# Rows for the sums over d: brought by 16 transfers a tile, or turned on TensorE

## The edit

From tile 1 on `turn_x` is gone. Sixteen transfers a tile, eight for each half, take the first 39 columns of eight samples from `thrice_sb` to `apart_sb` with sample and dimension on the partitions, and `spread_fields` reads `apart_sb`, not `work_ps`. They stand in SyncE's order ahead of the source transfers of each half. The tripling of the next tile's rows waits for them. Tile 0 keeps its two turnings; the first moves into its first layer-1 chunk. In tile 1 the four lots of tile 2 move from slots 0 to 3 of chunk 1 to slots 2 and 3 of chunk 1 and slots 1 and 2 of chunk 2, and the tripling of tile 2's rows moves from chunk 0 to chunk 1 on ScalarE. Ahead of chunk 1 the order changes: the context matmuls (`given`) are split around the second look-up, VectorE copies two of the first four lots, and `sum_d(0)` goes ahead of `layer1(1, 0)`.

```diff
@@ -118,6 +118,7 @@
         source_sb = sb("source_sb", [128, 2, SOURCES, COLS // 2])
+        apart_sb = sb("apart_sb", [128, CHUNKS * GROUPS, F])
         spread = sb("spread", [128, CHUNKS * GROUPS, 2, FO])
@@ -234,7 +236,9 @@
         def lot_slot(t, c, slot):
-            return slot if 1 <= t < TILES - 1 and c == 1 else None
+            if t == 1:
+                return {(1, 2): 0, (1, 3): 1, (2, 1): 2, (2, 2): 3}.get((c, slot))
+            return slot if 1 < t < TILES - 1 and c == 1 else None
...
         def _(sp):
@@ -276,6 +280,14 @@
                     bring_source(t, h, SOURCES, g, LAST[g])
+            def bring_apart(t, h):
+                sp.wait_ge(rows_tripled, 2 * (t + 1))
+                sp.wait_ge(spread_ready, 2 * (t - 1) + h + 1)
+                for g in range(2 * GROUPS * h, 2 * GROUPS * (h + 1)):
+                    sp.dma_start(apart_sb[:, g, :], thrice_sb[8 * g:8 * (g + 1), :, 0:F])\
+                      .then_inc(apart_loaded[h], 16)
             def load_first_ids(t):
@@ -304,10 +316,14 @@
                     load_hot_ids(t + 1)
+                if t >= 1:
+                    bring_apart(t, 0)
                 if t < HOT_EARLY:
...
                     bring_sources(t, 0)
+                if t >= 1:
+                    bring_apart(t, 1)
                 bring_sources(t, 1)
@@ -355,13 +371,19 @@
+            def last_rows_brought(t):
+                act.wait_ge(turned, LOTS * t)
+                for h in range(2):
+                    if t >= 2:
+                        act.wait_ge(apart_loaded[h], 16 * 2 * GROUPS * (t - 1))
             def triple_rows(t, half):
...
                     act.wait_ge(hot_summed, hot_count(t))
-                    if t >= 1:
-                        act.wait_ge(turned, LOTS * t)
+                    last_rows_brought(t)
                 dims = slice(D // 2 * half, D // 2 * (half + 1))
@@ -394,7 +416,8 @@
                     act.wait_ge(multiplied, STEPS * CHUNKS * (t - 1))
-                    act.wait_ge(x_turned, 2 * (t - 1))
+                    if t == 2:
+                        act.wait_ge(x_turned, 2)
                 to = x_sb[t % 2][:, :].rearrange("p (b d) -> p b d", d=D)[:, :, LOT * lot:LOT * (lot + 1)]
@@ -459,11 +482,12 @@
             act.wait_ge(ctx_loaded, 16 * 3)
-            for m in range(M1 // 128):
+            copy_given(0)
+            triple_part(0, False)
+            for m in range(1, M1 // 128):
                 copy_given(m)
-            triple_part(0, False)
             triple_part(0, True)
-            for lot in range(LOTS):
+            for lot in range(0, LOTS, 2):
                 copy_lot(0, lot, first_turned_ps[lot])
@@ -492,6 +516,9 @@
                         copy_y(t - 1)
+                if t == 1 and c == 1:
+                    triple_part(t + 1, False)
+                    triple_part(t + 1, True)
                 for slot in (1, 2):
@@ -505,10 +532,7 @@
                     relu_m1(t - 1)
-                if c == 0 and HOT_EARLY <= t + 1 < SPLIT_TILES:
-                    triple_part(t + 1, False)
-                    triple_part(t + 1, True)
-                elif c == 0 and SPLIT_TILES <= t + 1 < TILES:
+                if c == 0 and SPLIT_TILES <= t + 1 < TILES:
                     triple_rows(t + 1, 0)
@@ -555,12 +579,17 @@
             def spread_fields(m):
-                dve.wait_ge(x_turned, m + 1)
-                if m >= 2:
+                if m < 2:
+                    dve.wait_ge(x_turned, m + 1)
+                else:
+                    dve.wait_ge(apart_loaded[m % 2], 16 * 2 * GROUPS * (m // 2))
                     dve.wait_ge(gram_ready, 2 * m - 2)
...
                 shape = [128, many, 2, F]
-                x = work_ps[:, 0:many * F].rearrange("p (g o f) -> p g o f", g=many, o=1)
+                if m < 2:
+                    x = work_ps[:, 0:many * F].rearrange("p (g o f) -> p g o f", g=many, o=1)
+                else:
+                    x = apart_sb[:, many * (m % 2):many * (m % 2 + 1), :].rearrange("p g (o f) -> p g o f", o=1)
                 mask = own_sb[:, :].rearrange("p (g s f) -> p g s f", g=1, f=1)
@@ -613,12 +642,14 @@
-            def first_eight(t):
+            def first_near_is_one(t):
                 dve.wait_ge(first_ids_loaded[t], 16)
-                digits(t, t + 1, 4 * t + 1)
+                digits(t, t + 1, (1, 2)[t])
                 near_is_one(first_near[t], 0, HOT, DEEP8, 2 * t + 1)
                 near_is_one(first_near[t], HOT, HOT_FIRST, DEEP10, 2 * t + 2)
-                dve.wait_ge(hot_pick_ready, 4 * t + 1)
+            def first_eight(t):
+                dve.wait_ge(hot_pick_ready, (1, 2)[t])
                 for i in range(len(HOT_GROUPS)):
@@ -632,29 +663,37 @@
             dve.wait_ge(numbers_loaded, 16)
+            first_near_is_one(0)
             first_eight(0)
+            first_near_is_one(1)
             first_ten(0)
...
             dve.tensor_tensor(w0_sb[:, :, :], w0ab_sb, w0ba_sb, ALU.add).then_inc(w0_ready, 1)
+            for lot in range(1, LOTS, 2):
+                dve.wait_ge(turned, lot + 1)
+                dve.tensor_copy(x_sb[0][:, :].rearrange("p (b d) -> p b d", d=D)[:, :, LOT * lot:LOT * (lot + 1)],
+                                first_turned_ps[lot][0:ROWS, :].rearrange("p (d b) -> p b d", d=LOT))\
+                   .then_inc(turned_copied, 1)
+            multiply(0, range(STEPS))
             dve.wait_ge(own_loaded, 16)
-            multiply(0, range(STEPS))
+            spread_fields(0)
             for n in range(CHUNKS * TILES):
...
                     multiply(n + 1, (0, 1))
-                if c % 2 == 0:
+                if c % 2 == 0 and n >= 1:
                     spread_fields(n // 2)
@@ -697,6 +736,9 @@
                                          stop=(k == NP - 1))
+                    if k == 4:
+                        pe.wait_ge(selected_copied, SOURCES)
+                        turn_x(0)
                 last.then_inc(h1t_ready, 1)
             def select_source(t, j):
@@ -834,10 +876,11 @@
             pe.wait_ge(ctx_loaded, 16 * 3)
-            for m in range(M1 // 128):
-                given(m)
+            given(0)
             first_eight(1)
             first_ten(1)
+            for m in range(1, M1 // 128):
+                given(m)
             pe.wait_ge(ident_loaded, 16)
@@ -853,23 +896,19 @@
                 hot, lots = hot_slots(t, c), [lot_slot(t, c, slot) for slot in range(LOTS)]
-                if n >= 1:
+                if n == 1:
+                    sum_d(0)
+                    layer1(1, 0)
+                elif n >= 2:
                     layer1(n, 0)
                     sum_d(n - 1)
-                if c % 2 == 0:
-                    if n >= 1:
-                        pe.wait_ge(spread_ready, n // 2)
-                    if c == 2 and lot_slot(t, 1, LOTS - 1) is not None:
-                        pe.wait_ge(turned_copied, LOTS * (t + 2))
-                    if c == 0 and t < HOT_EARLY:
-                        pe.wait_ge(selected_copied, SOURCES * (t + 1))
-                    turn_x(n // 2)
+                if n == 2:
+                    pe.wait_ge(spread_ready, 1)
+                    turn_x(1)
+                if n == CHUNKS:
+                    pe.wait_ge(selected_copied, SOURCES * 2)
                 if lots[0] is not None:
-                    if hot_slots(t, c - 1):
-                        pe.wait_ge(hot_picked, hot_count(t + 1))
-                    if lots[0] >= 1:
-                        pe.wait_ge(turned_copied, LOTS * (t + 1) + lots[0])
-                    pe.wait_ge(spread_ready, n // 2 + 1)
+                    pe.wait_ge(hot_picked, hot_count(t + 1))
                     turn_lot(t + 1, lots[0], work_ps)
@@ -890,15 +929,15 @@
                             pe.wait_ge(hot_made, 2 * HOT_EARLY + t)
-                            pe.wait_ge(spread_ready, n // 2 + 1)
+                            pe.wait_ge(turned_copied, LOTS * (t + 1))
                         else:
...
                     if lots[slot] is not None:
-                        if lots[slot] >= 1:
+                        if lots[slot] == 0:
+                            pe.wait_ge(hot_picked, hot_count(t + 1))
+                        else:
                             pe.wait_ge(turned_copied, LOTS * (t + 1) + lots[slot])
-                        else:
-                            pe.wait_ge(spread_ready, n // 2 + 1)
                         turn_lot(t + 1, lots[slot], work_ps)
```

More of the change, by code:

```diff
@@ L198, in build @@
         x_turned = sem("x_turned")
+        apart_loaded = [sem(f"apart_loaded{h}") for h in range(2)]
         spread_ready = sem("spread_ready")
@@ L634, in first_ten @@
                                       ALU.subtract).then_inc(hot_within, 1)
-                    dve.wait_ge(hot_within, 4 * t + 2 + i)
+                    dve.wait_ge(hot_within, 3 * t + 3 + i)
                     one = within10[:, t, mine].rearrange("p (f k) -> p f k", k=1)
@@ L640, in first_ten @@
```

(4 more changed lines are left out.)

## The computation

```python
e = jnp.stack([tbl_0[ids[:, 0]], ..., tbl_38[ids[:, 38]]], axis=1)   # 1024 x 39 x 16, float32
x0 = h = e
for W in (W0, W1):
    Wr = W[:, :, 0].reshape(Hout, 39, Hk)
    h = jnp.einsum('bfd,bqd,hfq->bhd', x0, h, Wr)
    outs.append(h)
z = jnp.sum(jnp.concatenate(outs, axis=1), axis=2)                    # 1024 x 256
h = jnp.maximum(jnp.concatenate([z, dense_ctx], axis=1) @ W_top1 + b_top1, 0.0)
h = jnp.maximum(h @ W_top2 + b_top2, 0.0)
y = h @ W_top3
```

## Baseline

| | before |
|---|---|
| time, median of 3 | 437.9 us (436.78 to 438.57) |
| profiled execution: its time, its span | 437.83 us, 436.0 us |
| TensorE matmul busy | 417.6 us (96%) |
| TensorE matmul busy from 203 to 251 us | 48.00 of 48.00 us |
| VectorE, ScalarE, GpSimd busy | 193.1, 142.8, 243.3 us |
| mean granted TensorE clock | 0.977 |
| chain that ended last, by engine | PE 74%, POOL 18% |

### Profiler output for the unedited kernel

The page is one execution under the profiler, slowest core; times in us unless marked ns, Lnnn a source line. Parts: engine busy times, 40 slices in busy tenths (PEclk is TensorE's granted clock), DMA queues, the critical chain, the costliest instruction groups (busy, mean ns, idle before and its releaser), DMA issues.

```text
span 436.0 us, 9558 instructions
## 1 busy us (share of the span) xinstructions
PE 417.6 (96%) x4184; PEld 392.0 (90%) x4184; DVE 193.1 (44%) x264; ACT 142.8 (33%) x191; POOL 243.3 (56%) x232
## 2 busy tenths in 40 slices
PE   0999899998999999999999999999999999999987
PEld 0765899698999999999999999999999999999977
DVE  1738663581356514680447324760468135533100
ACT  3464035314331333341332343232334232203211
POOL 5777787787777777787777777777700000000000
PEclk9957889999999999999999999999999999999999
DMA  7952530361163205620373116520460016200000
GB/s 242 383 181 56 164 92 8 99 194 20 40 191 113 56 8 150 185 57 8 80 193 96 33 16 184 146 54 8 126 186 21 2 51 198 80 2 2 2 0 2
DMA packets 20992, 40.62 MB, mean 93 GB/s; under 512 B 8062, under 2 KB 11877, under 8 KB 20822
## 3 DMA queue, kind: packets, MB, share of 16 engines
q1 hardware_dynamic: 13014, 36.71, 27.5%
q0 software_dynamic: 7296, 1.88, 4.5%
q10 hardware_dynamic: 640, 1.42, 0.9%
HBM read 13.62 MB, written 0.00 MB: 31 GB/s over the span
## 4 chain that ended last, share of the span: by engine, by line
PE 74%; POOL 18%; issue 5%; DMA 1%; ACT 1%; DVE 0%; POOLq 0%
PE h1t_ps L685 40%; POOL rows_sb L321 18%; PE top_ps L727 14%; PE gram_ps L717 7%; PE top_ps L744 3%; PE work_ps L781 3%; PE work_ps L800 2%; PE work_ps L792 2%; PE top_ps L737 1%; PE top_ps L736 1%; PE top_ps L751 1%; DMA rows_sb<-tbl,ids_sb 1%; DMA ids_sb<-ids 0%; PE h1t_ps L767 0%; ACT gram L354 0%
## 5 line engine op out<-in xcount | busy, mean ns | idle before, releaser
L321 POOL DMA_INDIRECT rows_sb<-tbl,ids_sb x228 | 243.1, 1066 | 71.8 <-issue 69.2
L685 PE MATMUL h1t_ps<-w_sb,prods 117*128 117x128 f32 x1736 | 214.3, 279 | 1.4 <-DVE prods L553 1.2
L685 PEld LDWEIGHTS h1t_ps<-w_sb,prods 117*128 117x128 f32 x1736 | 202.7, 193 | 6.7 <-issue 3.1
L553 DVE TENSOR_TENSOR prods<-source_sb,x_sb 117x512 f32<-117x512 f32 x64 | 59.1, 957 | 54.5 <-PE h1t_ps L685 42.8
L727 PE MATMUL top_ps<-gram,w_sb 128*128 128x128 f32 x624 | 71.1, 276 | 1.4 <-ACT gram L354 1.4
L727 PEld LDWEIGHTS top_ps<-gram,w_sb 128*128 128x128 f32 x624 | 70.3, 192 | 1.5 <-ACT gram L354 1.5
L553 DVE TENSOR_TENSOR prods<-source_sb 117x1024 f32<-117x1024 f32 x64 | 58.2, 951 | 0.0
L354 ACT ACTIVATE gram<-gram_ps 128x1280 f32<-128x1280 f32 x32 | 39.6, 1236 | 55.2 <-PE gram_ps L717 55.2
L343 ACT ACTIVATE h1t_sb<-h1t_ps 128x512 f32<-128x512 f32 x31 | 18.5, 597 | 97.3 <-PE h1t_ps L685 97.3
L576 DVE TENSOR_TENSOR m_sb<-top_ps,given_m 128x512 f32<-128x512 f32 x7 | 4.8, 692 | 78.1 <-PE top_ps L737 78.1
L717 PE MATMUL gram_ps<-spread,h1t_sb 32*128 32x80 f32 x1024 | 36.3, 278 | 0.7 <-ACT h1t_sb L343 0.7
(11 more groups left out here) (73 smaller groups left out, 268.1 us busy)
## 6 DMA issues: line engine op xcount, KB each, us to landing
source_sb<-x_sb SPq DMA_DIRECT2D x154, 156.0 KB
rows_sb<-tbl,ids_sb POOLq DMA_INDIRECT x228
hot_near<-hot_ids SPq DMA_DIRECT2D x6, 512.0 KB, 3.8
w_sb<-w SPq DMA_DIRECT2D x1, 2496.0 KB, 18.4
source_sb<-x_sb SPq DMA_DIRECT2D x22, 78.0 KB
prods<-hot_ids SPq DMA_DIRECT2D x2, 640.0 KB, 7.8
prods<-hot_ids SPq DMA_DIRECT2D x2, 512.0 KB, 9.2
hot_tab_sb<-hot_tab ACTq DMA_DIRECT2D x1, 644.0 KB, 10.7
```

Of the source, the lines that this page charges most:

```text
L321: pool.indirect_dma_start(rows_sb[t % 2][:, f, :], None, tables[f], bass.IndirectOffsetOnAxis(ap=ids_sb[:, t, f:f + 1], axis=0))\
L553: dve.tensor_tensor(to[0:ROWS, k:k + many, :], part[0:ROWS, low:low + many, :], one.to_broadcast([ROWS, many, CHUNK]), ALU.mult).then_inc( ...
L685: last = pe.matmul(h1t_ps[n % 2][:, g, :], at, w0_sb[0:rows_of(k), k, :], start=(k == 0), stop=(k == NP - 1))
```

## Timing with the edit

Slower: a run takes 0.57% more time than it did.

| | before | after |
|---|---|---|
| time, median of 19 runs | 438.57 us (436.37 to 440.77) | 440.73 us (438.01 to 443.52) |
| ratio to before, 95% interval | | 1.0057 (1.0034 to 1.0081) |
| span of the profiled execution | 436.0 us | 439.9 us |
| TensorE matmul busy | 417.6 us | 414.6 us |
| mean granted TensorE clock | 0.977 | 0.961 |

The account below looks back on a forecast made before the run. TensorE, busy 96% of the span, was taken to bound the kernel. Leaving chunk 8's first group about 1 us earlier, plus 7.3 us from 12 later turnings, gave 8 to 9 us saved: 429 us, between 425 and 433.

Parts of the forecast that it names:

- The turnings are on TensorE's path and worth 0.61 us each: On TensorE, 14 of 16 turnings of eight transposes go, 0.61 us each: 8.5 us, 1.22 us in each tile.
- The transfers bring no wait in the steady tiles: On SyncE's queue, 16 more transfers take about 14 us of a 48 us tile that has about 20; no wait expected.
- The gathers of tile 2's rows do not move: Tile 2's rows are tripled only when the last gathers land, at 106.33, and those gathers stay where they were.
- The new start saves some 4 us, of which little survives: Ahead of chunk 5, less waiting around the first lots and sums filling chunk 1's wait save some 4 us; little survives.
- Tile 2's late lots let chunk 8 wait, but TensorE leaves it 1 us earlier than before: Last lot copied about 118.7, chunk 8's products some 2.4 us later; TensorE waits, yet leaves that group about 1 us earlier.
- A wait costs its own length: Unstated in the forecast: its sum for TensorE, 8 to 9 us saved, names no clock loss after the chunk 8 wait.

## Review

### Why the prediction was wrong

**The main cause.** The saving came in, and two waits that the new order puts on TensorE cost more. Removing turnings saves 6.73 us from the start of tile 1's second layer to the end. The new start costs 4.95 us up to the start of tile 0's second layer, and tile 2's later lots 5.68 us from there to tile 1's: +3.9 us of span in the profiled executions, a ratio of 1.0057 (1.0034 to 1.0081) in the timed runs. With only tile 2's lots and the tripling of its rows put back the kernel took 434.70 us, ratio 0.9900 (0.9831 to 0.9968); with only the order up to the first layer-1 chunk put back 434.87 us, ratio 0.9889 (0.9818 to 0.9961). Either one turns the loss into a gain. The two do not add up: with both put back, and chunk 1's order too, it took 434.33 us, and TensorE waits 5.0 us for tile 2's rows there.

- *The turnings are on TensorE's path and worth 0.61 us each.* Right: 1.68 us from the start of the sums to that of the layer-1 group became 1.07, and all five kernels with the transfers take 285.7 to 287.4 us from tile 1's second layer to the end, against 292.5.
- *The transfers bring no wait in the steady tiles.* Right: in the changed kernel TensorE is busy 270.00 of the 270 us from 150 to 420. Eight of them took SyncE 5.3 us, 0.66 each where the forecast put 0.88.
- *The gathers of tile 2's rows do not move.* This failed. With the transfers and all order as before the rows came 1.7 us later (108.04 for 106.33), and TensorE waited 5.0 us for them, not 1.1. One gather of 5.1 us, 1.5 us behind the start of tile 1's second eight transfers, stands in all five kernels with the transfers, and the longest without them takes 2.03 us. That the transfers hold it is read from this coincidence; no run moved the transfers alone.
- *The new start saves some 4 us, of which little survives.* This step failed; it cost 4.95. I read what each engine stops waiting for and did not follow ScalarE's order: the tripling put between the context copies waits 6.15 us for gathered rows, the copies behind it keep TensorE's banks, and TensorE stands 3.9 us. With only ScalarE's order put back tile 0's second layer came 4.3 us earlier and the kernel took 437.32 us. The sums that were to fill the wait for chunk 1's products brought nothing either: with the order ahead of them put back, tile 0's second layer began at 94.44 us with them and at 92.35 with chunk 1's order (and the first turning's place) put back too. With them TensorE came sooner to chunk 2's sources, waited 1.7 us for them, and had a clock of 0.57 from 60 to 70 us. All these are single executions, and their clock at the start differs by itself: over 36 to 50.6 us it was 0.77 in the kernel before and 1.00 with the same order and the transfers.
- *Tile 2's late lots let chunk 8 wait, but TensorE leaves it 1 us earlier than before.* The mechanism was right, its size was not. I put the last lot's copy at 118.7, from a TensorE some 4 us ahead; it came at 127.8, from one 5 us behind. More telling: the wait does not depend on that. It was 3.2 us in the changed kernel, 3.3 with ScalarE's order at the start back, and 3.4 with the whole start back, since lots, sources and TensorE move together. With tile 2's lots and tripling put back it was gone. What costs is the distance: from the last copy to the products of the ninth source transfer are 12.6 us (127.8 to 140.4), and the later slots leave TensorE 9.4 us of work for it (to 137.2).
- *A wait costs its own length.* Not said in the prediction, but its sum rests on it, and it failed. From the start of tile 0's second layer to that of tile 1's it took 54.65 us, and 46.58 with only tile 2's lots and tripling put back: 8.07 us for a wait of 3.2. The other 4.9 us fall in the stretch behind it, where the granted clock was 0.50, 1.2 of 2.4 GHz, from 140.4 to 149. The Trainium skill, "TensorE: Matmul & The Clock Gate", Part 1, says that an idle engine falls to 1.2 GHz. The traces agree for all seven waits of 3.2 to 5.0 us behind the first look-ups, over all five kernels with the transfers: a clock of 0.50 follows each. Shorter waits went either way. In the kernel before, the wait of 1.1 us for tile 2's rows left the clock at 1.00, while one of 1.2 us in chunk 1 was followed by 0.57 from 56 to 60 us.

The transfers alone, with all order as before, took 434.33 us, ratio 0.9919 (0.9888 to 0.9950), so the order turned a gain of 0.8% into a loss of 0.6%. What kept them from the 2% of fourteen turnings was the wait of 5.0 us for tile 2's rows with half clock behind it: the stretch between the two second layers took 53.91 us, 4.9 more than before, though two turnings in it were gone. The late lots removed that wait and put the one ahead of chunk 8 in its place. Start and lots put back together, with chunk 1 in its new order, was not tried.

### What to carry to other kernels

Work taken off the bounding engine brings it sooner to whatever does not come sooner with it, here the gathered rows of tile 2, and the gain stays only where nothing ahead is fixed. So putting back two harmful parts need not bring the sum of their gains. When an operation is moved later to fill a wait, follow the chain behind it, here lot, copy, nine transfers, product, and compare its length with the work that is left on the bounding engine. An operation moved up in an engine's order brings its waits along, for all that stands behind it.

### What the runs showed of the hardware

One wait of TensorE cost more than twice its length: 8.07 us for 3.2, of which 4.9 us fell in the stretch at a granted clock of 0.50 behind it. The length of a wait does not give its price. With the transfers alone a wait of 5.0 us was followed by a clock of 0.50 only from 108.8 to 112 us, 1.00 again from 114, and from the first lot of tile 2 to the second took 6.12 us in place of 3.85, so the clock cost some 2.3 us. A wait of 1.7 us, in the first group of chunk 2 with the start put back, was followed by a clock of 0.57 from 60 to 70 us, and one of 1.2 us in the kernel before by 0.57 from 56 to 60, as its row shows:

```profile
56.00:60.00 4.00, 4.00 (x26) 3.95 (x21) 3.17 (x4) 1.24 (x1) 3.39 (x3) 0.57 0.73 178
```

The start of the kernel before, too, had a granted clock of 0.50 in a stretch in which TensorE did not wait: from 24.8 to 30.6 us, in the context matmuls of 16 rows by 512 columns and the second look-up, its row shows it busy 5.80 of 5.80 us:

```profile
24.80:30.60 5.80, 5.80 (x17) 3.43 (x16) 0.64 (x1) 3.76 (x4) 4.28 (x6) 0.50 0.45 144
```
